# A fused transformer block on one core: the output projection issued before the expert ranks

### Which function is being tuned?

```python
h = concat([cls, patchify(x) @ W + b], axis=1)      # 16 images, 37 rows of 256
h = concat([h, txt], axis=1)                        # 16 x 165 x 256
q, k, v = rope(...), rope(...), ...                 # layernorm(h) @ W_qkv.T, 16 heads of 16
attn = softmax(where(causal, q @ k.T / 4, -inf)) @ v
h = h + attn @ W_o.T                                # the output projection
n = layernorm(h)
gates = softmax(top_k(n @ router_w, 2))             # 8 experts, 2 for each row
e = gelu(n @ w1[e] + b1[e]) @ w2[e] + b2[e]         # 256 -> 1024 -> 256
h = h + sum_e gate_e * (normalize(n + e) * gamma[e] + beta[e])
```

### What does the change do?

TensorE's list in the attention loop has two neighbouring entries exchanged. Nothing else of the program differs: the same instructions, banks and semaphores.

```diff
@@ -1104,10 +1104,10 @@
                     scores(b - 1, 1 - par, 2)
                 if there(b - 2):
                     scores_turned(b - 2, par, 2)
+                if there(b - 3):
+                    project(b - 3)
                 if there(b - 4):
                     ranks(b - 4)
-                if there(b - 3):
-                    project(b - 3)
                 if there(b - 1):
                     scores(b - 1, 1 - par, 3)
                 if there(b - 2):
```

### What does the profiler show before the change?

The page is one execution under the profiler, slowest core; times in us unless marked ns, Lnnn a source line. Parts: engine busy times, 40 slices in busy tenths (PEclk is TensorE's granted clock), DMA queues, the critical chain, the costliest instruction groups (busy, mean ns, idle before and its releaser), DMA issues. The chain is left out here.

```text
span 711.4 us, 20894 instructions
## 1 busy us (share of the span) xinstructions
PE 582.9 (82%) x7129; PEld 463.3 (65%) x7130; DVE 478.8 (67%) x1254; ACT 360.1 (51%) x750; POOL 427.2 (60%) x512
## 2 busy tenths in 40 slices
PE   4846878888888888977772099999999999999990
PEld 2624556656566665655551079898898898987770
DVE  0436778888888898897753245777667766866751
ACT  1124566656565566664522074564654645645640
POOL 5313447777877778758755212755756657667643
PEclk9887898879778888797865589999999999999995
DMA  7333444434444444443211650423323233233222
GB/s 241 94 107 103 108 114 128 125 88 137 122 122 127 135 129 130 117 115 93 71 51 49 181 206 16 61 47 45 52 38 59 45 44 47 32 42 51 33 24 22
DMA packets 77133, 63.12 MB, mean 89 GB/s; under 512 B 39084, under 2 KB 72152, under 8 KB 76664
## 3 DMA queue, kind: packets, MB, share of 16 engines
q1 hardware_dynamic: 49512, 30.23, 15.7%
q0 software_dynamic: 14224, 11.95, 11.0%
q10 hardware_dynamic: 13312, 19.80, 8.8%
HBM read 36.04 MB, written 17.54 MB: 75 GB/s over the span
## 5 line engine op out<-in xcount | busy, mean ns | idle before, releaser
L1255 PE MATMUL HP<-xh,W1H 128*128 128x256 f16 (+1 forms) x464 | 119.8, 260 | 0.5 <-issue 0.5
L1256 PE MATMUL HP<-xl,W1H 128*128 128x256 f16 (+1 forms) x464 | 118.8, 258 | 0.0
L1257 PE MATMUL HP<-xh,W1L 128*128 128x256 f16 (+1 forms) x464 | 118.7, 257 | 0.0
L1270 PE MATMUL OP<-W2H,hh 128*128 x392 | 106.8, 273 | 0.0
L1272 PE MATMUL OP<-W2H,hl 128*128 x392 | 106.8, 273 | 0.0
L1271 PE MATMUL OP<-W2L,hh 128*128 x392 | 106.8, 273 | 0.0
L1350 DVE TENSOR_TENSOR hl<-hf,hh 128x512 f16<-128x512 f32 (+1 forms) x116 | 82.0, 713 | 28.9 <-ACT hh L1317 28.5
L462 POOL DMA_INDIRECT slots<-XR,slotu x64 | 87.5, 1368 | 22.6 <-issue 19.9
L1307 ACT ACTIVATE hf<-HP,stage 128x256 f32<-128x256 f32 (+1 forms) x232 | 88.4, 432 | 23.8 <-PE HP L1257 23.2
L1429 POOL TENSOR_TENSOR xb<-X,b2s 128x512 f32<-128x512 f32 (+1 forms) x29 | 30.5, 1054 | 104.4 <-DVE stage L1358 88.6
L1441 POOL DMA_INDIRECT out<-y,du x49 | 81.8, 1669 | 13.3 <-issue 11.5
(11 more groups left out here) (197 smaller groups left out, 1518.8 us busy)
## 6 DMA issues: line engine op xcount, KB each, us to landing
stage<-in_w ACTq DMA_DIRECT2D x32, 512.0 KB, 5.9
X<-slots SPq DMA_DIRECT2D x20, 258.0 KB, 2.7
KA<-qkhl SPq DMA_DIRECT2D x96, 41.2 KB
QA<-qkhl SPq DMA_DIRECT2D x96, 41.2 KB
out<-HR SPq DMA_DIRECT2D x15, 128.0 KB
W2L<-in_patch_t SPq DMA_DIRECT2D x6, 288.0 KB, 8.5
H<-in_txt SPq DMA_DIRECT2D x16, 91.0 KB
HR<-in_txt SPq DMA_DIRECT2D x15, 91.0 KB
```

The lines of the kernel that those rows point to most:

```text
L1255: mm(out, wh, xh[:, par, k, 0:n], start=(k == 0), stop=False)
L1256: mm(out, wh, xl[:, par, k, 0:n], start=False, stop=False)
L1257: ins = mm(out, wl, xh[:, par, k, 0:n], start=False, stop=(k == KD - 1))
L1270: mm(OP[par][:, half, :], hh[:, par, f, rows], wh, start=(f == 0), stop=False)
```

### What were the times without the change?

| what | value |
|---|---|
| time, median of 3 | 716.87 us (716.58 to 718.7) |
| profiled execution | 713.12 us, span 711.4 us |
| TensorE busy | 582.9 us (82%) |
| VectorE busy | 478.8 us (67%) |
| GpSimd busy | 427.2 us (60%) |
| ScalarE busy | 360.1 us (51%) |
| granted TensorE clock, mean | 0.867 of full speed |

### What did the forecast say?

The prediction saw each attention round as a loop between TensorE and VectorE, neither busy throughout. Gains of 2.8 us and 1.2 us summed to 4.0 us, from 716.9 to 712.9 us, range 708.5 to 716.8 us.

### Faster or slower?

New time over old: 0.9895, so faster.

The changed kernel took 709.02 us (median of 11 runs, 704.63 to 713.15) against 715.86 us before (11 runs, 713.46 to 718.7). The ratio is 0.9895 with a 95% interval of 0.9869 to 0.9921: by the ratio about 7.5 us less (5.7 to 9.4), by the medians 6.8 us. Gains in us are worked out from the ratios from here on.

What follows compares the result with a forecast made beforehand.

Steps and rivals of the forecast that it cites:

- The path that it gave: Attention rounds: the projection fills TensorE's wait for the counts, so fourth scores move from 208.75 to about 208.35 us.
- The ranks' wait goes almost wholly: TensorE's wait for the counts, 14 times and 14.2 us in total, is filled by about 2.5 us of projection.
- Only 0.4 to 0.5 us of the 1.15 is worth time: VectorE frees the score banks only by 208.35 us, so its 0.98 us wait for fourth scores shrinks to about 0.5.
- The later ranks hurt nobody: VectorE reads the ranks only after the fourth pair of maxima, whose scores stand behind ranks and projection; no cost.
- 0.4 us in half of 14 rounds, 2.8 us: Gain from earlier fourth scores; swallowed in rounds where VectorE's residual waits for DMA rows (7 rounds already, 4.4 us).
- Nothing ahead of the first exchanged entry: Outside the attention loop's rounds the prediction gave no gain; it said only that the expert stage is unchanged.
- 1.2 us once in the drain: Draining rounds have no maxima and VectorE waits 1.82 us for the projection; 1.2 us of gain taken once.
- The rival: Earlier weight transfers collide with the residual rows' load, 0.2 us or more per round, about 719.5 us; slower: chance 0.07.

### Why was the prediction right in its mechanism and too small in its size?

The prediction added 2.8 us for the full rounds and 1.2 us for the drain to 4.0 us. The path that it gave held, and the sizes were too small: the change brought 7.5 us (5.7 to 9.4) and, measured again, 5.9 us (3.8 to 7.9).

**The cause.** The fourth scores were late in the old order, and VectorE with them. There TensorE stood still about 1.15 us before the ranks and then ran the projection. When the projection ran at the lower clock, the two together ended about 0.4 us after VectorE had emptied the score banks, so the fourth scores, and VectorE's maxima of them, came that much late. The new order puts the projection into the wait. In undisturbed rounds (those in which the counts were ready at their usual 7 us and the third maxima began at their usual 8 us) the fourth maxima began on average 10.12 us after VectorE's rotation in the kernel before (9 rounds) and 9.80 us in the changed one (11 rounds). The run that shows it is the one that kept the old order and its whole wait (12.5 us in 11 waits) and only shortened the projection from 12 matmuls to 4: its fourth maxima began 9.73 to 10.00 us after the rotation in rounds 4 to 14, 9.86 us on average, and it took 707.98 us, a ratio of 0.9879 (0.9835 to 0.9924), as fast as the change (0.9895 and 0.9918). So the wait as such cost nothing in these rounds; what cost time was the part of wait and projection together that reached beyond the release of the banks. That run also issues 8 matmuls fewer in each round; the same 8 taken from the new order brought nothing (0.9910, 0.9874 to 0.9945, against 0.9918 and 0.9895), so it is not the work saved as such that made it fast.

**The ranks' wait goes almost wholly: right.** It went from 14.2 us in 14 waits to none. It came back as a wait for the score banks, 3.7 us before and 15.2 us after, which does not delay the fourth maxima.

**Only 0.4 to 0.5 us of the 1.15 is worth time: right.** VectorE's wait for the fourth scores was 0.98 us in the round read before and 0.48 us in a round after. With the new order and the projection cut to 4 matmuls the ratio was 0.991, no better than the change alone: past the release of the banks there is nothing left to gain at this place.

**"The later ranks hurt nobody": right in the full rounds, wrong in the drain.** Rounds 17 and 18 have no maxima for VectorE to work at, and in round 17 it waits 1.54 us for the ranks instead of 0.44.

**"0.4 us in half of 14 rounds, 2.8 us": the term that was too small against the timed runs.** The prediction took 0.4 us from every second round and nothing from the others, because VectorE would wait there for the residual's rows, loaded by a DMA. With the new order in the full rounds alone (those with a new image, up to round 15) the kernel took 710.67 us, a ratio of 0.9941, or 4.2 us less (2.7 to 5.8). The traces do not show more than the prediction had. From 85 to 335 us VectorE waited 12.3 and 13.5 us for the fourth scores in the two traces with the old order in the full rounds, and 10.0 to 10.2 us in the three with the new one, 2.8 us less. Part of that is taken back as foreseen: its wait for the residual's rows was 4.4 and 1.6 us with the old order and 3.9 to 6.0 us with the new one. What is left is 1.6 us in the 12 steps from the first residual sum (238.7 and 241.5 us against 237.6, 238.8 and 239.0), less than the 2.8 us forecast, and less than a single disturbance: in one of those steps VectorE waited 2.9 us for a DMA of input rows.

**Nothing ahead of the first exchanged entry: the term that the sum does not have.** The prediction let everything outside the exchanged rounds stand as it was. In the traces VectorE's rotation of round 3, before any exchanged entry, starts at 79.93 to 81.88 us in the four programs with the old order in the full rounds and at 76.80 to 79.42 us in the four traces with the new one, 2.3 us earlier on average, though their edits act only later. With the 1.6 us of the steps that is 3.9 us, close to the 4.2 us timed. Why the start differs is open, and so it is not shown that the late scores alone make up the 4.2 us.

**1.2 us once in the drain: a term that was too small.** VectorE's 1.82 us of waiting for the projection in round 17 is gone, but two steps gained and not one (the prediction took all draining rounds to be without maxima; round 16 still has those of the last image): the last two steps between residual sums went from 13.75 and 13.05 us to 12.40 and 12.33 us, 2.1 us in all. The new order in the drain alone measured 1.8 us less, a ratio of 0.9975 (0.9946 to 1.0005), which by itself does not exclude no gain. With 4.2 and 1.8 for the prediction's 2.8 and 1.2 the sum is 6.0 us, between the two measurements of the whole, 5.9 and 7.5 us; the forecast was 4.0.

**Was it the clock?** The prediction did not speak of it, and in the kernel before it decided which undisturbed rounds lost. This chip has two clocks for TensorE here, 1.2 and 2.4 GHz, seen as 0.42 or 0.27 us for each matmul of the projection, and as 2.5 or 1.3 us for its twelve. In the kernel before, the two undisturbed rounds in which the projection ran at the full clock had their fourth maxima at 9.78 and 9.79 us, with the wait and without any loss. In the changed kernel a projection at the lower clock was harmless: its ranks began 8.4 to 9.0 us after the rotation instead of 7.0, and the maxima still began by 9.95. A higher mean clock need not bring a gain: with the projection issued twice in the old order the granted clock from 85 to 335 us was 0.92 instead of 0.82, and the time was 1.0029 (1.0000 to 1.0059) of before. That run pays for the copy as well, so the price of the clock by itself was not measured. The Trainium skill, "TensorE: Matmul & The Clock Gate", section "Back-to-back issue gap", gives as the start-to-start time of isolated matmuls the columns divided by 1.2 GHz when the clock is low (cold), and the columns divided by 2.4 GHz plus 2.5 ns when it is high (warm); for 256 columns that makes an estimate of 213 and 109 ns. The trace agrees, for matmuls back to back and each with a weight load of its own: the starts are 0.21 and 0.11 us apart.

**The rival** that the prediction named, earlier transfers colliding with the load of the residual's rows until the kernel is slower, did not occur to that size: that wait was 4.4 us before and 6.0 us after in the first pair of traces but 3.9 us in the second trace of the change, and the kernel became faster.

**What stays open.** The profiled executions differ by 4.0 us in span. Of these, 1.9 us stand before the rotation of round 3 (80.90 and 78.96 us), 1.1 us in the 12 steps between residual sums, 0.2 us in the draining rounds and 0.8 us behind them. The drain shows so little because the step into round 16 was 1.9 us longer after the change (18.03 against 16.16 us), while TensorE waited 2.1 us instead of 1.4 for a DMA of q and k. Whether the earlier start is chance of the loads at the start or something that belongs to the program was not tried. No single trace can carry a gain of this size; the 4.2 us rests on the timed runs.

### What carries over to other kernels?

Where one engine waits on a list in order and the next entry of its list is ready, exchange them; but price the exchange not by the wait that goes, but by how far wait and work together reach beyond the next moment at which another engine releases something. Then count the rounds in which they do reach beyond it, from several rounds and not from one, at both clocks of TensorE. Look at the draining rounds by themselves, since less work stands there between an engine and what it waits for: here the last two steps became 1.35 and 0.72 us shorter, and the ranks, whose delay cost nothing in a full round, cost VectorE 1.1 us more of waiting in round 17.

### What did the runs show of the hardware?

The lower clock appeared although TensorE never stood still for long. In the kernel before, the longest wait of TensorE from 85 to 335 us was 1.5 us, and the granted clock there was 0.82; the projection after the wait for the counts ran at half speed in 7 of 9 undisturbed rounds. With the wait filled by a copy of the projection the clock of that stretch was 0.92, but not every round ran faster: the copy itself ran at half speed in some. Which of the two clocks a given stretch gets differed from round to round with the same instructions.
